# Units 8 to 15 of a projection split by VectorE alone, with other buffers and new fill lists

**Profile.** One profiled execution on the slowest core, in us unless ns is written; L12 is line 12 of the kernel. 1 busy time (PEld: TensorE's weight loads), 2 busy tenths in 40 slices (PEclk: granted clock), 3 DMA queues, 4 the chain that ended last, 5 costly groups with the idle time before them and its releaser, 6 DMA issues.

```text
span 183.7 us, 3754 instructions; the slowest of 8 cores (181.1 to 183.7 us)
## 1 busy us (share of the span) xinstructions
PE 173.6 (95%) x1242; PEld 151.8 (83%) x1242; DVE 97.0 (53%) x303; ACT 96.6 (53%) x258; POOL 39.3 (21%) x58
## 2 busy tenths in 40 slices
PE   7899897999999999999999999999988999999894
PEld 7877685888787887987989999988977999988792
DVE  2349940243997225974695557633496454560400
ACT  3157984243689553533365465673345555676250
POOL 4203110061321003784050503501251000000300
PEclk9999999999999999999999999999999999999999
DMA  4899699887998306995000568849300069100000
GB/s 119 249 355 242 197 343 314 306 248 247 265 336 296 129 4 114 284 274 192 0 0 0 116 200 269 274 124 223 123 0 0 0 131 347 41 0 4 0 0 29
DMA packets 16194, 29.36 MB, mean 160 GB/s; under 512 B 1456, under 2 KB 7344, under 8 KB 16176
## 3 DMA queue, kind: packets, MB, share of 16 engines
q1 hardware_dynamic: 15888, 28.97, 52.3%
q10 hardware_dynamic: 288, 0.16, 0.3%
HBM read 29.00 MB, written 0.13 MB: 159 GB/s over the span
## 4 chain that ended last, share of the span: by engine, by line
PE 88%; DVE 4%; issue 3%; ACT 2%; POOL 1%; DVEq 0%; ACTq 0%; POOLq 0%
PE bank L892 13%; PE bank L889 13%; PE quad L1088 8%; PE quad L1101 8%; PE bank L1135 7%; PE bank L1123 7%; PE quad L1110 4%; PE quad L1065 4%; PE bank L1002 4%; PE bank L959 4%; PE bank L1073 4%; PE quad L944 2%; PE bank L974 2%; PE bank L920 2%; PE bank L908 1%
## 5 line engine op out<-in xcount | busy, mean ns | idle before, releaser
L456 ACT ACTIVATE keys<-bank,vec 128x256 f32<-128x256 f32 x32 | 15.2, 474 | 22.7 <-PE bank L889 22.4
L775 DVE TENSOR_REDUCE nm<-quad 128x1 f32<-128x257 f32 x32 | 13.6, 424 | 21.3 <-PE quad L1101 21.0
L564 ACT ACTIVATE pt<-quad 128x256 f32<-128x256 f32 x32 | 12.3, 383 | 20.7 <-PE quad L1110 20.7
L642 DVE TENSOR_TENSOR vals<-bank,v_bias 128x256 f32<-128x256 f32 x32 | 13.3, 416 | 17.1 <-PE bank L892 15.6
L364 POOL TENSOR_TENSOR kv_l<-raw_kv,kv_h 128x512 fp32r<-128x512 f32 x12 | 15.8, 1327 | 29.9 <-DVE kv_h L650 29.9
L892 PE MATMUL bank<-raw_kv,encT 128*128 128x256 f32 x80 | 21.3, 389 | 0.4 <-DVE vals L642 0.4
L889 PE MATMUL bank<-encT,raw_kv 128*128 128x256 f32 x80 | 20.9, 384 | 0.0
L1088 PE MATMUL quad<-hT,raw_q 128*128 128x128 f32 x128 | 19.7, 277 | 0.0
L1135 PE MATMUL bank<-raw_o,c 128*128 128x256 f32 x64 | 19.3, 384 | 0.0
L570 ACT ACTIVATE pr<-quad,nm 128x257 f32<-128x257 f32 x32 | 15.1, 472 | 7.6 <-DVE nm L775 7.6
L1101 PE MATMUL quad<-keys,qT 128*128 128x257 f32 x64 | 19.1, 379 | 0.0
(11 more groups left out here) (108 smaller groups left out, 341.4 us busy)
## 6 DMA issues: line engine op xcount, KB each, us to landing
raw_kv<-in_kv SPq DMA_DIRECT2D x16, 512.0 KB, 10.8
raw_vb<-in_vb SPq DMA_DIRECT2D x16, 256.0 KB, 9.4
raw_q<-in_q SPq DMA_DIRECT2D x16, 256.0 KB, 5.1
raw_o<-in_o SPq DMA_DIRECT2D x16, 256.0 KB, 4.8
w_up<-in_w SPq DMA_DIRECT2D x1, 1024.0 KB, 14.1
w_down<-in_w SPq DMA_DIRECT2D x1, 1024.0 KB, 19.2
w_up<-in_wf SPq DMA_DIRECT2D x4, 256.0 KB, 5.5
w_down<-in_wf SPq DMA_DIRECT2D x4, 256.0 KB, 6.3
```

The source lines that it names most:

```text
L456: act.activation(unit_keys(u)[:, r, 0:S], fill_bank(p)[:, 0:S], ACT.Identity, bias=col("bk", 2 * u + r), scale=1.0).then_inc(f_key, 1)
```

**Starting point.**

| | before |
|---|---|
| time, median of 3 runs | 185.43 us (184.07 to 186.48) |
| profiled execution, its own time | 185.47 us |
| span of its slowest core | 183.7 us |
| spans of the 8 cores | 181.1 to 183.7 us |
| granted TensorE clock | 1.0 on every core |

**Reference program.**

```python
# layer 0: D = 256, 16 heads of 16: self attention, cross attention, MLP (gelu tanh, 256 -> 1024 -> 256)
x = _L0_xattn_ref(x, ctx_2048, ...)
# layer 1: D = 256, 16 heads of 128, T = 256 keys, twice, then an MLP (gelu erf)
def _cross_attention(q_in, kv_in, wq, bq, wk, bk, wv, bv, wo, bo, bias_k, bias_v):
    qh = (q_in @ wq + bq).reshape(b, q_len, H, K)
    kh = (kv_in @ wk + bk).reshape(b, t, H, K)
    vh = (kv_in @ wv + bv).reshape(b, t, H, K)
    ...  # kh and vh get one more row each, bias_k and bias_v
    weights = softmax(qh . kh / sqrt(K))
    return (weights . vh).reshape(b, q_len, H * K) @ wo + bo
x = x + _cross_attention(_layer_norm(x), xf_1, ...)   # "wide"; xf_1 = ctx_2048
x = x + _cross_attention(_layer_norm(x), xf_2, ...)   # "last"; xf_2 = ctx_2048
x = x + gelu(_layer_norm(x) @ w_fc1 + b_fc1) @ w_fc2 + b_fc2
```

**Change tried.** Units 8 and 9 are split as well. VectorE makes the high half of each half unit and, right behind it, the low half; GpSimd keeps the layer norms' small steps and the bias rows. The low half is written over the raw weights themselves (`kv_l` shares their memory); the high halves lie in a ring of six half units in the memory of `enc_tok` and `w_qkv`. VectorE and GpSimd get more places for such work, and the lists of all engines are new. TensorE's four lists hold 15, 25, 16 and 8 fills before, and 14, 21, 15 and 14 after (the two attention parts of layer 0, with its MLP in the second, then "wide", then "last").

```diff
@@ -36,7 +36,13 @@
 HEAD_RING, PT_RING = 8, 6
 EARLY_UNITS = 8
 SLOTS = 12
-SPLIT_FROM, RING_W = 10, 2
+RING_H = 6
+
+
+SPLIT = ((8, 0), (8, 1), (9, 0), (9, 1), (10, 0), (10, 1), (11, 0), (11, 1), (12, 0), (12, 1), (13, 0), (13, 1), (14,
+    0), (14, 1), (15, 0), (15, 1))
+LOW_DVE = ((8, 0), (8, 1), (9, 0), (9, 1), (10, 0), (10, 1), (11, 0), (11, 1), (12, 0), (12, 1), (13, 0), (13, 1), (14,
+    0), (14, 1), (15, 0), (15, 1))
 LAG1, TAIL1 = 3, 5
 
 VEC = {}
@@ -57,23 +63,29 @@
 
 
 FILLS = {
-    "PE": [[2, 0, 1, 1, 0, 0, 0, 2, 0, 0, 1, 0, 1, 2, 1, 0, 0, 2, 2], [4, 0, 1, 1, 2, 0, 1, 2, 0, 0, 1, 0, 1, 2,
-        1, 4, 0, 1, 0, 0, 4], [1, 1, 1, 1, 1, 1, 1, 1, 1, 1, 1, 1, 0, 0, 0, 0, 0, 0, 0, 0, 0, 0, 4], [1, 1, 1,
-        1, 0, 0, 1, 1, 1, 1, 0, 0, 0, 0, 0, 0, 0, 0, 0, 0, 0, 0, 0]],
...
+    "PE": [[2, 0, 1, 1, 2, 1, 0, 1, 0, 0, 1, 0, 1, 1, 1, 0, 0, 1, 1], [4, 0, 1, 2, 0, 1, 0, 2, 0, 0, 1, 0, 1,
+        1, 1, 0, 3, 1, 0, 0, 3], [1, 1, 0, 2, 1, 1, 0, 0, 0, 0, 0, 0, 0, 0, 1, 0, 1, 1, 0, 0, 0, 2, 4], [2,
+        1, 0, 1, 1, 1, 0, 2, 1, 0, 1, 1, 0, 1, 0, 1, 0, 1, 0, 0, 0, 0, 0]],
...
+    "DVE, high": [[0, 0, 0, 0, 0, 0, 0, 0, 0, 0, 0, 0, 0, 0, 0, 0, 0, 0], [0, 0, 0, 0, 0, 0, 0, 0, 0, 0, 0, 0, 0, 1,
+        1, 0, 0, 0, 2], [0, 1, 0, 0, 1, 0, 0, 0, 0, 0, 0, 0, 0, 0, 0, 0, 0, 0, 0, 0, 0, 0, 0, 0, 0, 0, 0, 1,
+        0, 0, 0, 1, 0, 1, 1, 0, 0, 0, 1, 0, 1, 0, 0, 0, 0], [0, 0, 0, 1, 0, 0, 0, 0, 0, 0, 0, 0, 0, 0, 1, 0,
+        0, 1, 0, 0, 0, 1, 0, 0, 0, 0, 0, 0, 0, 0, 0, 0, 0, 0, 0, 0, 0, 0, 0, 0, 0, 0, 0, 0, 0, 0]],
...
+}
+POOL_PLACES = 8
 MLP_PARTS = 4
 RING_KV, RING_VB = 8, 4
 RING_Q, RING_O = 8, 7
-
-SPLITS = {2: (12, 0), 3: (12, 1), 6: (13, 0), 7: (13, 1), 10: (14, 0), 11: (14, 1), 16: (15, 0), 17: (15, 1)}
-
-LOWS = ((0, 0, 0), (0, 0, 2), (0, 0), (3, 0, 1), (0, 0, 0))
 
 
 def build(nc, x_in, enc_in, mask_self, mask_cross, consts, vec_in, row_in, w_qkv_in, w_ao_in, w_q_in, w_kv_in,
@@ -110,16 +122,26 @@
         encT = sb("encT", [P, KD, S])
         w_up, w_down = sb("w_up", [P, KD, FF]), sb("w_down", [P, NF, D])
 
+
+        stack.append(ExitStack())
         raw_kv = sb("raw_kv", [P, RING_KV, 4 * D])
+        stack.pop().close()
+        kv_l = sb("kv_l", [P, RING_KV, 4 * D], f32r)
         raw_vb = sb("raw_vb", [P, RING_VB, 2, 2 * HD1])
         v_bias = sb("v_bias", [P, RING_VB, 2 * HD1])
         keys = [sb("keys0", [P, EARLY_UNITS, 2, SP])]
         vals = [sb("vals0", [P, EARLY_UNITS, KT, 2 * HD1])]
 
 
+
+        encTh, encTl = sb("encTh", [P, KD, S], f32r), sb("encTl", [P, KD, S], f32r)
         stack.append(ExitStack())
-        enc_tok = sb("enc_tok", [P, KT, D])
-        w_qkv, w_ao = sb("w_qkv", [P, KD, 3 * D]), sb("w_ao", [P, KD, D])
+        enc_tok, w_qkv = sb("enc_tok", [P, KT, D]), sb("w_qkv", [P, KD, 3 * D])
+        stack.pop().close()
+        kv_h = sb("kv_h", [P, RING_H, 2 * D], f32r)
+
+        stack.append(ExitStack())
+        w_ao = sb("w_ao", [P, KD, D])
         w_q, w_kv, w_co = sb("w_q", [P, KD, D]), sb("w_kv", [P, KD, 2 * D]), sb("w_co", [P, KD, D])
         mask = [sb(f"mask{a}", [P, S]) for a in range(2)]
         pen = [sb(f"pen{a}", [P, S]) for a in range(2)]
@@ -151,9 +173,6 @@
         vals.append(sb("vals1", [P, SLOTS - EARLY_UNITS, KT, 2 * HD1]))
 
 
-        encTh, encTl = sb("encTh", [P, KD, S], f32r), sb("encTl", [P, KD, S], f32r)
-        kv_h, kv_l = sb("kv_h", [P, RING_W, 4 * D], f32r), sb("kv_l", [P, RING_W, 4 * D], f32r)
-
 
 
 
@@ -183,7 +202,7 @@
 
         m_up, m_gelu, m_down = sem("m_up"), sem("m_gelu"), sem("m_down")
 
-        enc_hi, enc_lo, kv_hi, kv_lo = (sem(n) for n in ("enc_hi", "enc_lo", "kv_hi", "kv_lo"))
+        enc_hi, enc_lo, kv_hi, kv_lo, kv_lo2 = (sem(n) for n in ("enc_hi", "enc_lo", "kv_hi", "kv_lo", "kv_lo2"))
         q_scaled, vb_diff, kb, f_mm, f_key, f_val = (sem(n) for n in (
             "q_scaled", "vb_diff", "kb", "f_mm", "f_key", "f_val"))
 
@@ -232,6 +251,14 @@
         def weights_of(u, c):
 
             return slice(c * 2 * D, (c + 1) * 2 * D)
+
+        def low_part(i):
+
+            u, c = SPLIT[i]
+            return (t[:, u % RING_KV, weights_of(u, c)] for t in (kv_l, raw_kv))
+
+        def lows_before(i, by_dve):
+            return sum((half in LOW_DVE) == by_dve for half in SPLIT[:i])
 
         def fill_bank(p):
             return bank[6 + p % 2]
@@ -347,22 +374,20 @@
         @block.gpsimd
         def _(pool):
             room, filled = places("POOL"), [0]
-            low_room, split = (n for part in LOWS for n in part), [SPLIT_FROM]
+            low_room = places("POOL, low")
+            lows = (i for i in range(len(SPLIT)) if SPLIT[i] not in LOW_DVE)
 
             def more():
                 for _ in range(next(low_room)):
-                    for c in range(2):
-                        split_lo(split[0], c)
-                    split[0] += 1
+                    split_lo(next(lows))
                 for _ in range(next(room)):
-                    value_bias(filled[0] + 1)
+                    value_bias(filled[0])
                     filled[0] += 1
 
-            def split_lo(u, c):
-                at = weights_of(u, c)
-                pool.wait_ge(kv_hi, 2 * (u - SPLIT_FROM) + c + 1)
-                pool.tensor_tensor(kv_l[:, u % RING_W, at], raw_kv[:, u % RING_KV, at], kv_h[:, u % RING_W, at],
-                                   ALU.subtract).then_inc(kv_lo, 1)
+            def split_lo(i):
+                pool.wait_ge(kv_hi, i + 1)
+                low, weights = low_part(i)
+                pool.tensor_tensor(low, weights, kv_h[:, i % RING_H, :], ALU.subtract).then_inc(kv_lo, 1)
 
             def layer_norm(c):
                 t = ln_tile(c)
@@ -397,27 +422,28 @@
             pool.wait_ge(init, 1)
             for c in range(KT):
                 layer_norm(c)
-            value_bias(0)
             for a, part in enumerate(PART):
-                more()
+                for _ in range(POOL_PLACES):
+                    more()
                 if a == 0:
                     add_bias(0)
+                    more()
                 layer_norm(a + 2)
-                more()
+                for _ in range(POOL_PLACES):
+                    more()
                 add_bias(a + 1)
                 more()
-
+                more()
             layer_norm(4)
-            more()
+            for _ in range(POOL_PLACES):
+                more()
             add_bias(3)
-            more()
-
             for ph, part in enumerate(WIDE):
-                more()
+                for _ in range(POOL_PLACES):
+                    more()
                 layer_norm(5 + ph)
                 more()
                 add_bias(4 + ph)
-                more()
 
 
         @block.scalar
@@ -602,8 +628,16 @@
         @block.vector
         def _(dve):
             room, filled = places("DVE"), [0]
+            high_room, high = places("DVE, high"), [0]
 
             def more():
+                for _ in range(next(high_room)):
+                    if high[0] == 0:
+                        encoder_high()
+                        encoder_low()
+                    split_hi(high[0])
+                    split_lo(high[0])
+                    high[0] += 1
                 for _ in range(next(room)):
                     unit_value(filled[0])
                     filled[0] += 1
@@ -642,17 +676,32 @@
                 dve.tensor_tensor(unit_vals(u)[:, r, :], fill_bank(p)[:, 0:S], v_bias[:, u % RING_VB, :],
                                   ALU.add).then_inc(f_val, 1)
 
-            def split_hi(u, c):
-                at = weights_of(u, c)
-                dve.wait_ge(d_kv[u % RING_KV], 16 * (u // RING_KV + 1))
-                if u >= SPLIT_FROM + RING_W:
-                    dve.wait_ge(f_mm, 4 * (u - RING_W) + 4)
-                dve.tensor_copy(kv_h[:, u % RING_W, at], raw_kv[:, u % RING_KV, at]).then_inc(kv_hi, 1)
-
-            def split_encoder():
+            def encoder_high():
+                dve.wait_ge(enc_ev, 1)
                 dve.tensor_copy(encTh[:, :, :], encT[:, :, :]).then_inc(enc_hi, 1)
+
+            def encoder_low():
                 dve.wait_ge(enc_hi, 1)
                 dve.tensor_tensor(encTl[:, :, :], encT[:, :, :], encTh[:, :, :], ALU.subtract).then_inc(enc_lo, 1)
+
+            def split_hi(i):
+                u, c = SPLIT[i]
+                if i < RING_H:
+
+                    dve.wait_ge(enc_ev, 1)
+                    dve.wait_ge(a_vmm, 1)
+                else:
+                    v, b = SPLIT[i - RING_H]
+                    dve.wait_ge(f_mm, 4 * v + 3 + b)
+                dve.wait_ge(d_kv[u % RING_KV], 16 * (u // RING_KV + 1))
+                _, weights = low_part(i)
+                dve.tensor_copy(kv_h[:, i % RING_H, :], weights).then_inc(kv_hi, 1)
+
+            def split_lo(i):
+                if SPLIT[i] in LOW_DVE:
+                    dve.wait_ge(kv_hi, i + 1)
+                    low, weights = low_part(i)
```

(48 more changed lines are left out.)

**Forecast.** The prediction took TensorE to bound the kernel, busy for 173.6 of 183.7 us. From 185.4 us it took 1.2 for split fills and 1.5 for gaps and added 0.5 for VectorE: 183.2 us, range 179.8 to 186.2 us.

**Effect.** Faster: a run takes 3.6% less time than it did.

| | before | after |
|---|---|---|
| time, median | 185.86 us (4 runs) | 178.96 us (4 runs) |
| ratio, 95% interval | | 0.9639 (0.9551 to 0.9727) |
| profiled execution, its own time | 185.47 us | 178.66 us |
| span of the slowest core | 183.7 us | 176.8 us |
| spans of the 8 cores | 181.1 to 183.7 us | 175.9 to 176.8 us |

One of the four runs after took 207.12 us, with one die at a granted clock of 0.82; the ratio leaves it out.

The account below looks back on a forecast made before the run.

Parts of the forecast that it names:

- Split fills cost less: Units 8 and 9: eight fills at about 0.71 us split instead of 0.86 us in f32, 1.2 us off the path.
- The gaps: Tails of "wide" and "last", 1.3 us each, and 0.85 us at the head of "last": new fills recover about 1.5 us.
- VectorE's added work: 16 low parts and four more high parts, about 14 us, mostly off the path: 0.5 us charged for splits ahead of read-outs.
- The way to the slower side: Steps 15 to 18 of "wide": 4.4 us of splits plus the encoder's reach the path, about 190 us; slower by over 2%: 0.10.

**Why the prediction was wrong, and what the change did.**

The prediction named the right engine and direction, 183.2 us against 178.96 us measured, and missed the size: 2.2 us forecast, 6.9 us measured. Its sum was -1.2 us for split fills, -1.5 us for gaps of TensorE and +0.5 us for VectorE's added work. Measured were -1.2 us for the fills, about -4.5 us for gaps and VectorE together on the median core, and about -1 us for the lag of the slowest core. Point by point:

- **Split fills cost less.** It took 8 fills of 0.15 us, 1.2 us. With units 8 and 9 left unsplit and all else as after, the kernel took 179.55 us, 0.6 us more, and its median core 0.9 us more. About right.
- **The gaps: the step that failed first.** It looked at the ends ("tails") of the two wide attentions and at one wait at the head of "last", and counted on 1.5 of 3.4 us. The 1.3 us of each tail were a stretch in which the chain that ended last had no TensorE work; TensorE itself was idle for 0.18 us of it and had work for other heads in the rest. With the 1.33 us at the head of "last" that is 1.7 us of idle time, not 3.4 us, so the 1.5 us rested in the main on a wrong reading. Most of the gain lay elsewhere. By stages, apart from the fills' own work, "wide" lost 1.2 us, "last" 2.2 us and layer 0's first part 1.0 us. The last of these was in no term: two waits for ScalarE's probabilities and transposes, 0.9 us in before, are two fills in after. A fill costs 0.71 us of TensorE, but six more of them in "last" lengthened it by 2.0 us instead of 4.3 us: 1.6 us of idle time in before are 0.05 us in after.
- **VectorE's added work: the step with the wrong sign.** It charged 0.5 us for 14 us more of work (6.5 us by the profile). Its 0.7 us for a low part was right (0.69 us), but its 0.6 us for a high part held GpSimd's delays; alone it takes 0.42 us. It left out what GpSimd's subtractions did to VectorE. While GpSimd subtracted, VectorE's operations between SBUF buffers were held until it had finished: `pn` (the probabilities of a head) took 0.85 us instead of 0.35 us and so made the 1.33 us gap at the head of "last"; in another run it took 1.42 us, ending 0.15 us after GpSimd's last subtraction. The 1.64 us encoder subtraction takes 0.69 us in after. With the new places, the low parts on GpSimd and spaced out, and some high parts made earlier for that, the kernel took 182.00 us: making them on VectorE is worth 3.0 us there, 2.3 us on the median core. That hold is the exclusive lock that the Trainium skill describes ("SBUF — State Buffer", section "Who interferes with whom"): a VectorE instruction in a 2-port mode, or one with two SBUF inputs, and a GpSimd instruction that reads SBUF want the same port pair, and the later one "fully blocks". By that rule the trace agrees: all six long `pn` of before end 0.15 us after a GpSimd subtraction, and the reductions and read-outs from PSUM kept 0.43 and 0.40 us beside the same GpSimd work. That `pn`, with one SBUF tensor, ran in such a mode is shown by no row.
- **The slowest core.** The sum took the span of one core. The slowest core lies 1.4 us behind the median core in before (39 runs) and 0.45 us in after (3 runs), about 0.9 us of the 6.9.
- **The way to the slower side**, VectorE's splits ahead of what TensorE waits for, at about 190 us, is real but did not occur in this kernel. With VectorE's split and the old places of the fills the kernel took 187.18 us when the splits stood between the first heads, and 184.99 us (ratio 1.000) when they did not.

**The main cause** is the new places of the fills together with a split that no longer uses GpSimd; neither alone gives the whole. The places alone, with units 10 to 15 split by VectorE and GpSimd and GpSimd's low parts spaced out, gave 182.11 us (ratio 0.983; median core 178.7 us against 182.2 us). VectorE's split alone, with the old places, gave nothing (ratio 1.000, 0.996 to 1.004). Together they gave 0.964 (median core 176.5 us). One depends on the other because a half unit holds VectorE for 1.1 us in one piece, and TensorE only fails to notice when it has a fill in that step: with the single fills of the tails moved a few steps ahead, and nothing else changed but the read-outs that suit them, the kernel went from 178.96 to 181.03 us, with the splits on the chain. "Wide" shows it best. Without the fills' own work it took 33.5 us in before, 35.0 us with VectorE's split at the old places, 33.4 us with the new places and GpSimd's low parts, 33.4 us with VectorE's split and bare tails, and 32.3 us only with both changes whole. The quick low parts (1.1 us from raw weights to both halves, against 0.42 + 1.28 us through two engines) can also be made late, just ahead of late fills; with GpSimd making them that late, ahead of a layer norm, the kernel took 185.05 us.

Three things stay open. One is what makes up the 1.2 us of "wide", of which the tail is 0.35 us at most. One is how the 3 us between GpSimd's spaced low parts and VectorE's divide between the held operations, a small queue ahead of the layer norms and the slowest core's lag; by stages, 1.1 us of them are in "wide", 0.4 us each in the two parts of layer 0 and 0.3 us in "last". The last is whether VectorE's split would gain with the old places of the fills if it were placed better there, or kept clear of GpSimd's bias rows; two layouts were tried. The intervals of the kernels at 182 us are almost 2% wide, so a difference of half a per cent between them is not shown.

**What to carry to other kernels.**

A stretch in which the chain that ended last has no work of an engine is not a gap of that engine: look at its own timeline before counting on it. When filler work can be moved, price it by the stage that it leaves and the stage that it enters: it costs its duration where the engine is full and little where the engine waits. Before VectorE, 53% busy here, is charged for added work, look at what the added work frees: compare the shortest and the mean duration of its operations, and see which other engine runs while they are long. Move work to an in-order engine together with cover for the steps in which it will stand, and never behind it the two short operations that a layer norm waits for.

**What the runs showed of the hardware.**

A wait of TensorE of 1.9 us was followed, on some cores, by a stretch at half the clock. In the run with all low parts on GpSimd, TensorE waited for the layer norm ahead of "last" on every core. Its windows on the slowest core (us, busy time and count of PE, PEld, DVE, ACT, POOL, then the granted clock, the DMA share and GB/s):

```profile
124.00:126.00 2.00, 0.88 (x7) 0.88 (x8) 1.15 (x3) 0.46 (x1) 1.31 (x3) 0.97 0.00 0
126.00:128.00 2.00, 2.00 (x12) 2.00 (x11) 0.01 (x1) 0.47 (x1) 0.65 (x1) 0.50 0.00 0
128.00:130.00 2.00, 2.00 (x14) 2.00 (x14) 0.68 (x2) 0.29 (x1) 0.60 (x1) 0.67 0.00 0
130.00:132.00 2.00, 2.00 (x17) 1.89 (x16) 1.76 (x6) 0.78 (x4) 0.67 (x1) 1.00 0.00 0
```

The granted clock is 0.50, the level of 1.2 GHz, from 126 to 128 us and 0.67 in the mean of the next two, although TensorE was busy again by then. From 130 us on it is back at 1.00, 2.4 GHz. The three low windows add up to about 1.7 us of lost clock, an estimate from these rows. Not every core paid it:

```profile
core 5: 180.8 us, clock 1.000
core 6: 183.2 us, clock 0.991
```

Five of the eight cores show 0.991 in this profile, with spans of 181.0 to 183.2 us and waits of 1.94 to 1.96 us; the other three show 0.999 or 1.000, with spans of 180.4 to 181.1 us and waits of 1.92 us.

In the kernel before, 10 of 39 runs had a core at a clock of 0.991, and a span of 184.4 to 185.4 us; the median time of these runs is 186.65 us, that of the others 185.03 us. Where in them the clock fell is not known, and it is not all of such lateness: three more runs had a core of 184.6 to 185.2 us at 0.998 or 1.000. In the three runs after no core was that late. Since the slowest core is the metric, covering a long gap may pay more than its length; no run here isolates that.
